# Four chained layers on one core: layer 0 of batch 4 ahead of layer 1 of batch 3, row weights turned over three banks, another order of the last rounds

## Chip, cores and metric

The kernel runs on one core of a Trainium2 chip. The metric is the device time of one execution in microseconds (us). Five instruction streams work side by side and meet at semaphores: TensorE (PE), VectorE (DVE), ScalarE (ACT), GpSimd (POOL) and SyncE (SP), which issues most DMAs. Each stream runs strictly in the order in which it is written.

## What is computed

Eight batches of 128 rows by 512 features go through four layers, and each layer adds to its input. In layer 0 a common base weight, a bias and a rank-16 pair picked by an index are applied; in layers 1 and 2 a 512 by 512 weight picked by an index; in layer 3 a common weight plus a sign matrix made from a 0/1 mask, times a coefficient.

```python
def reference(x, ids_lora, ids_w1, ids_w2, coeff, mask, base_w, base_b, A, B, W1, W2, W3, b3):
    x = x + einsum('bsd,od->bso', x, base_w) + base_b \
          + einsum('bsr,bor->bso', einsum('bsd,brd->bsr', x, A[ids_lora]), B[ids_lora])
    x = x + einsum('bsi,boi->bso', x, W1[ids_w1])
    x = x + einsum('bij,bkj->bik', x, W2[ids_w2])
    x = x + einsum('bsi,oi->bso', x, W3) + b3 \
          + einsum('bsi,bio->bso', x, (2 * mask - 1)) * coeff[:, None, None]
    return x
```

## The kernel before

Below, "layer 1(3)" is layer 1 of batch 3. The batches are independent of one another; within a batch the layers follow one another. PE works on several batches in turn, so that while the result of one layer is moved through ACT and DVE, another batch's products run.

Layers 0 to 2 multiply in a split form: an operand is rounded (hi, on ACT) and its rest is kept (lo = value minus hi, on DVE or POOL), and hi·hi, hi·lo and lo·hi are added up in one PSUM bank. Layer 3 multiplies plain f32.

What stands behind one layer of one batch:
- The activation is turned on PE (`turn`, L794 to L797, called by `x0_turn` to `x3_turn`), rounded on ACT (`x_round` L416, `x3_copy`), and its rest made on DVE (`x_rest` L597).
- A weight of layers 1 and 2 comes from HBM. Most are read in 32-wide blocks and turned on DVE (`w_turn` L602, four instructions of 128x512), rounded on ACT in two halves (`w_round` L426, 128x1024 each), and the rest of each half is made on POOL (`w_rest` L358, 128x1024). The w1 of batches 4 and 6 (`ROWS`, L197) is read in rows instead, and turned on PE (`row_turn` L784), rounded on ACT (`row_round` L436) and its rest made on DVE (`row_rest` L615), in four pieces, all through one PSUM bank (`row_bank` L209): the next piece waits until the last one's rest is made.
- A mask becomes signs times coefficient on ACT (`signs` L466, four instructions a batch, alternating over PSUM banks 0 and 2 of `ps_wt`) and is added to W3 on DVE (`m3_add` L654).
- The results are added to the layer's input on ACT (`x1_out` L461; the base weight holds a diagonal, so that it is only a copy) and DVE (`x2_out` L645, `x3_out` L650, `y_out` L659).
- PE runs `layer0` (L870: half the products, the rank-16 products `h_products`, a turn handed in as `between`, the other half, then `lora_bias`), `layer1` (L884), `layer2` (L899) and `layer3` (L908). Before it opens, layer 0 waits until its PSUM bank is free: for batch 4 and later that is until `x3_out` of batch b-2 has read `ps_20`.

The order of each stream is written out by hand. Batches 0 to 3 start in single lines; from batch 4 on, a loop over rounds t = 4 to 7 (PE L969, DVE L721, ACT L559, POOL L396) issues layers 3(t-3), 2(t-2), 1(t-1) and 0(t). A tail after the loop closes batches 5 to 7. SP issues the loads batch by batch, in a loop of its own (L323), and waits where a buffer is still in use: w1 has two buffers, w2 two, the masks three.

Of the kernel before, what the change touches and what calls it, by code (L numbers as in the profile page):

```python
# [11 lines left out]
P = 128  # L12
# [3 lines left out]
def adapter_chain(nc, x, ids_lora, ids_w1, ids_w2, coeff, mask, base_w, base_b, lora_a, lora_b, w1, w2, w3, b3, out):  # L16
# [12 lines left out]
    with ctx:  # L29
# [146 lines left out]
        def layer0_bank(b):  # L176
            return flat(ps_wt[1]) if b in (2, 3) else ps_20[:]
# [31 lines left out]
        def row_bank():  # L209
            return ps_wt[1][:]  # L210
# [135 lines left out]
        def _(pool):  # L346
# [45 lines left out]
            w1_rest(2, 1)  # L392
            w2_rest(2, 0)
# [12 lines left out]
        def _(act):  # L406
# [123 lines left out]
            units_round(w3_t, W3, range(C // 2, C))  # L530
            w2_round(1, 0)
            w2_round(1, 1)
            act.wait_ge(coeff_ld, 16)
            nc.scalar.activation(coeff_two[:], coeff_all[:], ACT.Copy, scale=2.0).then_inc(coeff_ok, 1)
            nc.scalar.activation(coeff_neg[:], coeff_all[:], ACT.Copy, scale=-1.0).then_inc(coeff_ok, 1)
            act.wait_ge(coeff_ok, 2)
            act.wait_ge(unit_hi, W3 + C)
            signs(0, [0, 1])
            x3_copy(0)
            signs(0, [2])  # L540
            x1_out(2)
            x_round(2, 1)
            signs(0, [3])
            b_round(3)
            x_round(0, 3)
            a_round(3)
            w1_round(2, 0)
            x_round(1, 2)
# [3 lines left out]
            signs(1, range(C))  # L552
            w2_round(2, 0)
            x1_out(3)
            w2_round(2, 1)
            x_round(2, 2)
            w1_round(3, 0)
            w1_round(3, 1)
            for t in range(4, NB):  # L559
# [3 lines left out]
                signs(t - 2, [0])  # L563
# [26 lines left out]
        def _(dve):  # L590
# [117 lines left out]
            dve.wait_ge(bias3_ld, 16)
            y_out(0)
            x_rest(1, 2)  # L710
            x3_out(1)
            h_rest(3)
            m3_add(1, [0, 1])
            w2_turn(2, half[0])
            m3_add(1, [2])
            x2_out(2)
            w2_turn(2, half[1])
            m3_add(1, [3])
            w1_turn(3, half[0])
            w1_turn(3, half[1])  # L720
            for t in range(4, NB):  # L721
# [44 lines left out]
        def _(pe):  # L766
# [17 lines left out]
            def row_turn(b, k):  # L784
                if b in ROWS:
                    n = C * (rows1(b) - 1) + k
                    pe.wait_ge(w1_rows_ld[k], 16 * rows1(b))
                    before(pe, row_lo, n)
                    for c in range(C):
                        part = as_loaded(w1_raw[b % 2])[:, k, c * P:(c + 1) * P]  # L790
                        last = nc.tensor.transpose(row_bank()[:, c, :], part, ident[:])
# [47 lines left out]
            def sweep(dst, a, w, opens=False, closes=False):  # L839
                for c in range(C):  # L840
# [58 lines left out]
            def layer2(b):  # L899
# [5 lines left out]
                pe.wait_ge(*((unit_lo, W2 + C) if b == 0 else (w2_lo_ok, 2 * b)))  # L905
                sweep(layer2_bank(b), x_hi[2], w2_lo, closes=True).then_inc(mm[2], 1)
# [49 lines left out]
            layer1(1)  # L956
            x3_turn(0)
# [61 lines left out]
```

## Time and profile before

| what | value |
|---|---|
| median of 3 runs | 158.02 us (157.5 to 158.62) |
| the profiled execution's own time | 158.24 us |
| its span, first to last instruction | 156.1 us |
| PE busy in the span | 139.2 us (89%) |
| DVE, ACT, POOL busy | 105.2, 96.8, 71.9 us |
| HBM read, written | 30.68 MB, 2.10 MB |
| granted TensorE clock, mean | 0.989 of full speed |

The span leaves out 2.14 us of the execution's own time. The busy time of PE is modelled and counts the end of a matmul that the next one overlaps, so that starts of neighbouring rows tell more of a block's length than busy times do. "[1.06 <-DVE x_n L652]" behind a row is idle time of the engine just before it, and what ended it.

### The profile page before, as it was taken

Reading aid. Unit: us, or ns where it says so; the run is one execution under the profiler, and the core shown is the slowest. Engines: PE = TensorE matmul, PEld = TensorE weight load, DVE = VectorE, ACT = ScalarE, POOL = GpSimd, SP = SyncE. Lnnn points to the kernel's source line nnn. Section 1 sums busy time; section 2 is a strip of 40 time slices with the busy share of each in tenths; the row PEclk is TensorE's granted clock in tenths of the full one; section 3 lists DMA queues with packets and bytes.
Section 4 is the critical chain, followed back from the end, with each engine's and each line's share of the span. In section 5 each row is a group of like instructions: output and inputs, shape, how many; then the busy total and the mean of one; then the engine's idle time right before and its main releaser. Section 6 shows DMA issues by size and latency. Waiting matters only on the chain.

```text
span 156.1 us, 2440 instructions
## 1 busy us (share of the span) xinstructions
PE 139.2 (89%) x700; PEld 103.5 (66%) x700; DVE 105.2 (67%) x175; ACT 96.8 (62%) x149; POOL 71.9 (46%) x46
## 2 busy tenths in 40 slices
PE   6789999999798897886979999999879999998893
PEld 6568877887466772664965877488655875674571
DVE  0378718966829598749464796779464894988721
ACT  4486809687936778944563957595573849657310
POOL 1322211798733839945600469745600489505000
PEclk9999999999999999998799999999999999999999
DMA  5789999999999999999999999999999850010011
GB/s 153 251 275 363 226 231 307 209 289 210 214 315 198 197 210 308 198 265 358 246 206 206 313 251 210 375 274 213 217 333 205 212 191 2 0 67 0 0 71 68
DMA packets 37447, 32.94 MB, mean 211 GB/s; under 512 B 2552, under 2 KB 28152, under 8 KB 37434
## 3 DMA queue, kind: packets, MB, share of 16 engines
q1 hardware_dynamic: 36528, 31.86, 86.3%
q10 hardware_dynamic: 826, 0.66, 1.8%
q0 software_dynamic: 80, 0.26, 0.8%
q8 instruction: 6, 0.10, 0.3%
q14 instruction: 7, 0.06, 0.1%
HBM read 30.68 MB, written 2.10 MB: 210 GB/s over the span
## 4 chain that ended last, share of the span: by engine, by line
SPq 32%; PE 26%; DVE 15%; issue 12%; DMA 7%; ACT 6%; ACTq 0%; DVEq 0%
SPq L269 13%; PE ps L912 10%; DMA w_own<-in_L_cond_weight_dram 6%; SPq L295 5%; DVE w_t L608 5%; SPq L248 3%; DVE m L657 3%; SPq L231 3%; PE ps_xt L796 3%; SPq L240 2%; SPq L257 2%; ACT b_stack L454 2%; PE ps L841 2%; PE ps L834 2%; PE ps L836 2%
## 5 line engine op out<-in xcount | busy, mean ns | idle before, releaser
L361 POOL TENSOR_TENSOR w_lo<-w_t,w_hi 128x1024 fp32r<-128x1024 f32 x23 | 54.5, 2385 | 24.2 <-ACT w_hi L430 24.2
L430 ACT ACTIVATE w_hi<-w_t 128x1024 fp32r<-128x1024 f32 x24 | 25.2, 1058 | 15.9 <-DVE w_t L608 14.3
L599 DVE TENSOR_TENSOR x_lo<-ps_xt,x_hi 128x512 fp32r<-128x512 f32 x24 | 16.4, 685 | 22.8 <-ACT x_hi L419 22.7
L373 POOL TENSOR_TENSOR b_stack<-b_t,b_stack 32x512 fp32r<-32x512 f32 x8 | 12.5, 1566 | 40.6 <-ACT b_stack L454 40.6
L912 PE MATMUL ps<-m,x_t 128*128 128x512 f32 x56 | 26.0, 598 | 0.9 <-ACT x_t L424 0.9
L471 ACT ACTIVATE ps_wt<-m,coeff_neg,coeff_two 128x512 f32<-128x512 int32 x32 | 24.2, 775 | 3.4 <-DVE m L657 2.7
L657 DVE TENSOR_TENSOR m<-ps_wt,w_t 128x512 f32<-128x512 f32 x32 | 21.1, 668 | 4.6 <-ACT ps_wt L471 4.5
L796 PE MATMUL ps_xt<-ident,x_n 128*128 128x128 f32 x128 | 20.0, 281 | 3.6 <-DVE x_lo L599 1.1
L608 DVE STREAM_TRANSPOSE w_t<-w_own 128x512 f32<-128x512 f32 x32 | 20.5, 682 | 2.6 <-DMA w_own<-in_L_cond_weight_dram 2.6
L796 PEld LDWEIGHTS ps_xt<-ident,x_n 128*128 128x128 f32 x128 | 15.3, 145 | 10.0 <-issue 5.6
L419 ACT ACTIVATE x_hi<-ps_xt 128x512 fp32r<-128x512 f32 x24 | 14.2, 595 | 11.3 <-PE ps_xt L796 11.3
L912 PEld LDWEIGHTS ps<-m,x_t 128*128 128x128 f32 x56 | 9.9, 190 | 10.3 <-issue 7.9
L834 PE MATMUL ps<-w_hi,x_hi 128*128 128x512 f32 x32 | 12.8, 399 | 1.0 <-DVE y_n L662 1.0
L836 PE MATMUL ps<-w_hi,x_lo 128*128 128x512 f32 x32 | 12.5, 391 | 0.0
L835 PE MATMUL ps<-w_lo,x_hi 128*128 128x512 f32 x32 | 12.5, 389 | 0.0
L834 PE MATMUL ps<-base_hi,x_hi 128*128 128x512 f32 x20 | 8.9, 444 | 1.8 <-DVE x_n L652 1.6
L608 DVE STREAM_TRANSPOSE w_t<-base_raw 128x512 f32<-128x512 f32 x16 | 10.2, 683 | 0.3 <-DMA base_raw<-in_L_cond_weight_dram 0.3
L454 ACT ACTIVATE b_stack<-b_t 96x512 fp32r<-96x512 f32 x8 | 9.2, 1150 | 0.3 <-DVE b_t L638 0.2
L619 DVE TENSOR_TENSOR w_lo<-ps_wt,w_hi 128x512 fp32r<-128x512 f32 x8 | 5.5, 689 | 4.4 <-ACT w_hi L440 4.4
L836 PE MATMUL ps<-base_hi,x_lo 128*128 128x512 f32 x20 | 8.3, 416 | 0.0
L841 PE MATMUL ps<-w_hi,x_hi 128*128 128x512 f32 x28 | 8.2, 414 | 0.0
L638 DVE STREAM_TRANSPOSE b_t<-b_raw 96x512 f32<-96x512 f32 x8 | 5.6, 697 | 3.8 <-DMA b_raw<-in_L_cond_lora_B_w_dram 3.8
(97 smaller groups left out, 234.7 us busy)
## 6 DMA issues: line engine op xcount, KB each, us to landing
w_own<-in_L_cond_weight_dram SPq DMA_DIRECT2D x40, 256.0 KB, 7.7
m<-in_mask_Bx4096x_ik_dram SPq DMA_DIRECT2D x32, 256.0 KB, 6.1
base_raw<-in_L_cond_weight_dram SPq DMA_DIRECT2D x16, 256.0 KB, 7.7
w_own<-in_L_cond_weight_dram SPq DMA_DIRECT2D x4, 512.0 KB, 6.0
x_n<-in_x_dram SPq DMA_DIRECT2D x7, 256.0 KB, 6.7
out_dram<-y_n SPq DMA_DIRECT2D x7, 256.0 KB, 6.9
base_raw<-_L_cond_base_weight_dram SPq DMA_DIRECT2D x4, 256.0 KB, 4.4
w_raw<-in_L_cond_W_dram SPq DMA_DIRECT2D x4, 256.0 KB, 8.6
```

What stands on the lines that cost most here:

```text
L269: sp.dma_start(dst[q * Q:(q + 1) * Q], src.rearrange("a (k r) i -> (a r) k i", r=Q)).then_inc(s, 16)
L361: nc.gpsimd.tensor_tensor(lo[:, a:e], t_[:, a:e], hi[:, a:e].bitcast(F32), ALU.subtract).then_inc(lo_ok, 1)
L419: nc.scalar.activation(xh(l, b)[:], xt_bank(l)[:], ACT.Copy).then_inc(x_hi_ok[l], 1)
L430: nc.scalar.activation(dst[:, a:e], src[:, a:e], ACT.Copy).then_inc(ok, 1)
L471: nc.scalar.activation(sign_bank(c), mask_raw[b % 3][:, c], ACT.Identity, scale=coeff_two[:, b:b + 1], bias=coeff_neg[:, b:b + 1]).then_in ...
L599: nc.vector.tensor_tensor(xl(l, b)[:], xt_bank(l)[:], xh(l, b)[:].bitcast(F32), ALU.subtract).then_inc(x_lo_ok[l], 1)
L608: nc.vector.transpose(dst[:, c, :].rearrange("p (k j) -> p k j", j=Q), raw[b % 2].rearrange("p k (c j) -> p c k j", c=C)[:, c]).then_inc(t ...
L657: nc.vector.tensor_tensor(m3[b % 3][:, c], sign_bank(c), w3_t[:, c], ALU.add).then_inc(m3_ok, 1)
L796: last = nc.tensor.transpose(xt_bank(l)[:, c, :], rows[:, c * P:(c + 1) * P], ident[:])
L834: nc.tensor.matmul(dst, x_h[:, c], hi[:, c], start=(c == 0), stop=False)
L836: last = nc.tensor.matmul(dst, x_l[:, c], hi[:, c], start=False, stop=(closes and c == C - 1))
L912: last = nc.tensor.matmul(layer3_bank(b), x3_t[b % 2][:, c], m3[b % 3][:, c], start=(c == 0), stop=(c == C - 1))
```

## The change

Nothing is computed otherwise, and no instruction is added or left out. On each engine but SP the same instructions stand in another order, from batch 1's layer 1 on:

- PE: layer 0(4) stood behind layer 1(3) and the first piece of w1(4); now it stands between layer 2(2) and layer 1(3). It writes bank 1 of `ps_wt` and waits for `x1_out(3)` in place of `x3_out(2)`. The pieces of w1(4) are turned between the halves of layer 3(2) and after it, all ahead of layer 2(3). `x3_turn(0)` moves into the middle of layer 1(1), `x0_turn(3)` moves up.
- The pieces of w1(4) and w1(6) go over three PSUM banks (`ROW_BANKS`). A piece waits for the rest of an earlier one only where both use one bank; two of the banks are those of the signs, so PE waits for `m3_add` of an earlier batch, and the signs of the next batch wait for the pieces' rests.
- The last part of `layer2`, the products with w2's rest, waits for each half of that rest apart.
- DVE, ACT and POOL: the loop starts at round 6. In it, w1(t-1) is turned and rounded in round t, and no longer at the end of round t-1; w2(t-1) is turned after `h_rest(t)`, at the end of round t, and no longer between the signs. The tail has its own new order: w1(7) is turned there, w2(7) after layer 3(6)'s first `m3_add`.

```diff
         def layer0_bank(b):
-            return flat(ps_wt[1]) if b in (2, 3) else ps_20[:]
+            return flat(ps_wt[1]) if b in (2, 3, 4) else ps_20[:]
...
-        def row_bank():
-            return ps_wt[1][:]
+        ROW_BANKS = {4: (0, 2, 1, 2), 6: (1, 0, 2, 1)}
+
+        def row_bank(b, k):
+            return ps_wt[ROW_BANKS[b][k]][:]
```

POOL, the rounds:

```diff
-            for t in range(4, NB):
+            for t in range(6, NB):
+                w2_rest(t - 2, 0)
+                w2_rest(t - 2, 1)
+                w1_rest(t - 1, 0)
                 w1_rest(t - 1, 1)
                 b_rest(t)
-                w2_rest(t - 1, 0)
-                w2_rest(t - 1, 1)
-                w1_rest(t, 0)
+            w2_rest(LAST - 1, 0)
+            w2_rest(LAST - 1, 1)
+            w1_rest(LAST, 0)
             w1_rest(LAST, 1)
             w2_rest(LAST, 0)
```

ACT, in `signs` and in the loop:

```diff
+                    if c < 2 and b + 1 in ROW_BANKS:
+                        parts = [k for k in range(C) if ROW_BANKS[b + 1][k] == 2 * c]
+                        act.wait_ge(row_lo, C * (rows1(b + 1) - 1) + parts[-1] + 1)
...
+                w1_round(t - 1, 0)
                 x_round(1, t - 1)
+                w1_round(t - 1, 1)
                 b_round(t)
-                signs(t - 2, range(1, C))
-                w2_round(t - 1, 0)
-                w2_round(t - 1, 1)
+                signs(t - 2, range(C))
                 row_round(t, 0)
                 h_round(t)
-                w1_round(t, 0)
                 x3_copy(t - 2)
-                w1_round(t, 1)
                 row_round(t, 1)
+                w2_round(t - 1, 0)
                 x1_out(t)
                 x_round(2, t - 1)
                 row_round(t, 2)
+                w2_round(t - 1, 1)
```

PE, in `row_turn`, `layer0` and `layer2`:

```diff
-                    before(pe, row_lo, n)
+                    bank = ROW_BANKS[b][k]
+                    if bank in ROW_BANKS[b][:k]:
+                        pe.wait_ge(row_lo, C * (rows1(b) - 1) + ROW_BANKS[b].index(bank) + 1)
+                    elif bank == 1:
+                        pe.wait_ge(x_ok[1], 5)
+                    else:
+                        pe.wait_ge(m3_ok, C * (b - 2) + (C - 1 if bank == 0 else C))
...
-                if b == 3:
+                if b in (3, 4):
                     pe.wait_ge(x_ok[1], b)
-                elif b > 3:
+                elif b > 4:
                     pe.wait_ge(x_ok[3], b - 1)
...
-                pe.wait_ge(*((unit_lo, W2 + C) if b == 0 else (w2_lo_ok, 2 * b)))
-                sweep(layer2_bank(b), x_hi[2], w2_lo, closes=True).then_inc(mm[2], 1)
+                for h, (a, e) in enumerate(halves):
+                    pe.wait_ge(*((unit_lo, W2 + C) if b == 0 else (w2_lo_ok, 2 * b if b == LAST else 2 * b - 1 + h)))
+                    last = sweep(layer2_bank(b), x_hi[2], w2_lo, range(a, e), closes=True)
+                last.then_inc(mm[2], 1)
```

On PE, behind the turn of batch 3's layer 1 input (`x1_n`), before: layer 2(2) into `ps_20`, then layer 1(3) into `ps_31`.

```order
L796 MATMUL ps_xt1<-ident,x1_n 128x128 x4
L841 MATMUL ps_20<-w2_hi,x2_hi 128x512 x4
L841 MATMUL ps_20<-w2_hi,x2_lo 128x512 x4
L841 MATMUL ps_20<-w2_lo,x2_hi 128x512 x4
L834 MATMUL ps_31<-w1_hi,x1_hi 128x512
L835 MATMUL ps_31<-w1_lo,x1_hi 128x512
```

In the changed kernel, at the same place:

```order
L876 MATMUL ps_xt1<-ident,x1_n 128x128 x4
L921 MATMUL ps_20<-w2_hi,x2_hi 128x512 x4
L921 MATMUL ps_20<-w2_hi,x2_lo 128x512 x4
L921 MATMUL ps_20<-w2_lo,x2_hi 128x512 x4
L914 MATMUL ps_wt1<-base_hi,x0_hi0 128x512
L915 MATMUL ps_wt1<-base_lo,x0_hi0 128x512
```

Layer 0(4), which needs the base weight and no loaded weight, has moved ahead of layer 1(3), into a bank of its own.

On DVE, from `x2_out(6)` (`x2_n`) to the next use of the sign banks in round 7 and the tail (`w1_t` and `w2_t` are turned weights of batch 7 and 6 or 7, `h_stack` is `h_rest(7)`), before:

```order
L648 TENSOR_TENSOR x2_n<-ps_31,x1_n 128x4x4x32
L608 STREAM_TRANSPOSE w1_t<-base_raw 128x512 x2
L642 TENSOR_TENSOR h_stack<-ps_lora,h_stack 32x128
L608 STREAM_TRANSPOSE w1_t<-base_raw 128x512 x2
L599 TENSOR_TENSOR x2_lo<-ps_xt1,x2_hi 128x512
L608 STREAM_TRANSPOSE w2_t<-w2_own1 128x512 x2
L657 TENSOR_TENSOR m3_0<-ps_wt0,w3_t 128x512
```

In the changed kernel:

```order
L690 TENSOR_TENSOR x2_n<-ps_31,x1_n 128x4x4x32
L684 TENSOR_TENSOR h_stack<-ps_lora,h_stack 32x128
L650 STREAM_TRANSPOSE w2_t<-w2_own0 128x512 x4
L641 TENSOR_TENSOR x2_lo<-ps_xt1,x2_hi 128x512
L650 STREAM_TRANSPOSE w1_t<-base_raw 128x512 x4
L704 TENSOR_TENSOR y_n1<-ps_31,bias3 128x512
```

Weight turns have moved later: w2(6) stands behind `h_rest(7)`, w1(7) behind that.

On POOL, the last rows from `b_rest(6)` on, before (w2 halves of batch 6 follow `b_rest(7)`, w1(7) follows them):

```order
L373 TENSOR_TENSOR b_stack<-b_t,b_stack 32x512
L361 TENSOR_TENSOR w2_lo<-w2_t,w2_hi 128x1024 x2
L373 TENSOR_TENSOR b_stack<-b_t,b_stack 32x512
L361 TENSOR_TENSOR w2_lo<-w2_t,w2_hi 128x1024 x2
L361 TENSOR_TENSOR w1_lo<-w1_t,w1_hi 128x1024 x2
```

In the changed kernel, the piece ahead of `b_rest(6)`:

```order
L376 TENSOR_TENSOR b_stack<-b_t,b_stack 32x512
L364 TENSOR_TENSOR w2_lo<-w2_t,w2_hi 128x1024 x4
L364 TENSOR_TENSOR w1_lo<-w1_t,w1_hi 128x1024 x2
L376 TENSOR_TENSOR b_stack<-b_t,b_stack 32x512
```

The rests of w1(5) now stand ahead of `b_rest(6)` and behind those of w2(4); after `b_rest(6)` the order is as before.

## Rows read from the trace of the kernel before

**Rows 1.** Stretches: from:to, length, busy time of each engine, granted clock, DMA share.

```profile
62.36:72.20 9.84, 7.01 (x32) 5.13 (x32) 6.62 (x12) 6.65 (x10) 5.84 (x4) 1.00 1.13 263
72.20:91.30 19.10, 17.99 (x85) 13.68 (x86) 12.47 (x22) 11.35 (x18) 6.34 (x4) 0.91 1.13 260
...
96.40:107.20 10.80, 10.74 (x49) 7.59 (x49) 7.33 (x13) 8.29 (x12) 6.00 (x4) 1.00 1.10 294
```

**Rows 2.** PE in order of time, rows with idle time ahead of them.

```profile
40.47 0.65 PE L796 MATMUL ps_xt<-ident,x_n 128*128 128x128 f32 x4 [1.05 <-DVE x_n L648]
...
51.28 0.66 PE L796 MATMUL ps_xt<-ident,x_n 128*128 128x128 f32 x4 [1.06 <-DVE x_n L652]
...
62.36 0.63 PE L796 MATMUL ps_xt<-ident,x_n 128*128 128x128 f32 x4 [1.11 <-DVE x_lo L599]
...
66.73 0.47 PE L834 MATMUL ps<-w_hi,x_hi 128*128 128x512 f32 x1 [0.98 <-DVE y_n L662]
...
70.09 0.66 PE L791 MATMUL ps_wt<-ident,w_own 128*128 128x128 f32 x4 [0.39 <-DMA w_own<-in_L_cond_weight_dram]
72.23 0.47 PE L834 MATMUL ps<-base_hi,x_hi 128*128 128x512 f32 x1 [1.48 <-DVE x_n L652]
...
81.18 0.63 PE L791 MATMUL ps_wt<-ident,w_own 128*128 128x128 f32 x4 [0.93 <-DVE w_lo L619]
...
96.46 0.63 PE L796 MATMUL ps_xt<-ident,x_n 128*128 128x128 f32 x4 [0.36 <-ACT x_t L424]
...
110.63 0.63 PE L791 MATMUL ps_wt<-ident,w_own 128*128 128x128 f32 x4 [0.70 <-DVE w_lo L619]
...
115.48 0.63 PE L791 MATMUL ps_wt<-ident,w_own 128*128 128x128 f32 x4 [0.93 <-DVE w_lo L619]
...
130.67 3.70 PE L912 MATMUL ps<-m,x_t 128*128 128x512 f32 x8 [0.28 <-ACT x_t L424]
```

**Rows 3.** PE in order of time, a stretch with hardly a wait: starts of its blocks.

```profile
91.30 0.47 PE L834 MATMUL ps<-base_hi,x_hi 128*128 128x512 f32 x1 [0.15 <-DVE x_n L652]
...
95.51 0.60 PE L796 MATMUL ps_xt<-ident,x_n 128*128 128x128 f32 x4
...
97.37 3.70 PE L912 MATMUL ps<-m,x_t 128*128 128x512 f32 x8
...
104.09 0.39 PE L834 MATMUL ps<-w_hi,x_hi 128*128 128x512 f32 x1
...
106.82 0.60 PE L791 MATMUL ps_wt<-ident,w_own 128*128 128x128 f32 x4
```

**Rows 4.** SP's semaphore waits; then loads in time: DVE, SP, DMA to landing.

```profile
SPq L299 <- DVE y_n L662: 30.9, 3, 14.4
...
69.61 1.30 DVE L608 STREAM_TRANSPOSE w_t<-w_own 128x512 f32<-128x512 f32 x2 [2.20 <-DMA w_own<-in_L_cond_weight_dram]
...
91.00 3.21 SPq L263 DMA_DIRECT2D w_own<-in_L_cond_weight_dram  x4
...
w_own<-in_L_cond_weight_dram SPq DMA_DIRECT2D x4, 256.0 KB, 6.9
```

**Rows 5.** Groups of instructions: busy us, mean ns of one, idle before.

```profile
L361 POOL TENSOR_TENSOR w_lo<-w_t,w_hi 128x1024 fp32r<-128x1024 f32 x23 | 54.5, 2385 | 24.2 <-ACT w_hi L430 24.2
L430 ACT ACTIVATE w_hi<-w_t 128x1024 fp32r<-128x1024 f32 x24 | 25.2, 1058 | 15.9 <-DVE w_t L608 14.3
...
L608 DVE STREAM_TRANSPOSE w_t<-w_own 128x512 f32<-128x512 f32 x32 | 20.5, 682 | 2.6 <-DMA w_own<-in_L_cond_weight_dram 2.6
```

**Rows 6.** The tail in order of time: DVE, POOL, PE.

```profile
141.06 0.69 DVE L648 TENSOR_TENSOR x_n<-ps,x_n 128x512 f32<-128x512 f32 x1 [1.02 <-PE ps L836]
141.66 1.97 DVE L628 TENSOR_TENSOR w_lo<-w_t,w_hi 128x1024 fp32r<-128x1024 f32 x1
...
140.18 2.37 POOL L361 TENSOR_TENSOR w_lo<-w_t,w_hi 128x1024 fp32r<-128x1024 f32 x1 [5.27 <-ACT w_hi L430]
...
149.76 1.98 PE L928 MATMUL ps<-m,x_t 128*128 128x256 f32 x8
```

More of the change, by code:

```diff
@@ L392, in _ @@
             w1_rest(2, 1)
+            b_rest(4)
             w2_rest(2, 0)
@@ L535, in _ @@
             nc.scalar.activation(coeff_neg[:], coeff_all[:], ACT.Copy, scale=-1.0).then_inc(coeff_ok, 1)
+            units_round(w3_t, W3, range(C // 2, C))
             act.wait_ge(coeff_ok, 2)
@@ L538, in _ @@
             signs(0, [0, 1])
+            w2_round(1, 0)
             x3_copy(0)
+            w2_round(1, 1)
             signs(0, [2])
             x1_out(2)
+            x_round(0, 3)
+            signs(0, [3])
+            a_round(3)
             x_round(2, 1)
-            signs(0, [3])
             b_round(3)
-            x_round(0, 3)
-            a_round(3)
+            x_round(1, 2)
             w1_round(2, 0)
-            x_round(1, 2)
             w1_round(2, 1)
@@ L552, in _ @@
             signs(1, range(C))
+            b_round(4)
+            x1_out(3)
+            x_round(0, 4)
+            x_round(2, 2)
+            a_round(4)
             w2_round(2, 0)
-            x1_out(3)
             w2_round(2, 1)
-            x_round(2, 2)
+            x_round(1, 3)
             w1_round(3, 0)
+            signs(2, [0])
             w1_round(3, 1)
-            for t in range(4, NB):
+            signs(2, [1])
+            h_round(4)
+            x3_copy(2)
+            signs(2, [2, 3])
+            b_round(5)
+            x_round(0, 5)
+            x1_out(4)
+            a_round(5)
+            x_round(2, 3)
+            w2_round(3, 0)
+            row_round(4, 0)
+            row_round(4, 1)
+            w2_round(3, 1)
+            row_round(4, 2)
+            x_round(1, 4)
+            row_round(4, 3)
+            signs(3, range(C))
+            h_round(5)
+            x3_copy(3)
+            w2_round(4, 0)
+            x1_out(5)
+            x_round(2, 4)
+            w2_round(4, 1)
+            for t in range(6, NB):
                 x_round(0, t)
@@ L837, in products, with sweep @@
                 return last
-            def sweep(dst, a, w, opens=False, closes=False):
-                for c in range(C):
+            def sweep(dst, a, w, chunks=range(C), opens=False, closes=False):
+                for c in chunks:
                     last = nc.tensor.matmul(dst, a[:, c], w[:, c], start=(opens and c == 0), stop=(closes and c == C - 1))
@@ L955, in _ @@
             layer2(0)
-            layer1(1)
-            x3_turn(0)
+            layer1(1, lambda: x3_turn(0))
             a_turn(3)
+            x0_turn(3)
             x2_turn(1)
@@ L968, in _ @@
             x2_turn(2)
-            for t in range(4, NB):
-                if t > 4:
-                    x0_turn(t)
-                    a_turn(t)
+            layer3(1)
+            x1_turn(3)
+            layer2(2)
+            layer0(4, lambda: x3_turn(2))
+            layer1(3)
+            x0_turn(5)
+            a_turn(5)
+            x2_turn(3)
+            layer3(2, range(0, C // 2))
+            row_turn(4, 0)
+            row_turn(4, 1)
+            layer3(2, range(C // 2, C))
+            row_turn(4, 2)
+            x1_turn(4)
+            row_turn(4, 3)
+            layer2(3)
+            layer1(4)
+            layer0(5, lambda: x3_turn(3))
+            x2_turn(4)
+            for t in range(6, NB):
+                x0_turn(t)
+                a_turn(t)
                 row_turn(t - 1, 3)
```

116 lines of the change are left out of this document (72 added, 44 removed).

## The prediction

> **What bounds the kernel now.** I read the waits of PE first, because PE is the busiest engine. In the middle of the kernel it stands still seven times: 1.05, 1.06, 1.11, 0.98, 0.39, 1.48 and 0.93 us, 7.0 us together, between 40 and 82 us, and four times later, by 0.36 (behind layer 0(5)), 0.70, 0.93 and 0.28 [rows 2]. Then the stretches: between 62.36 and 72.20 PE is busy for 7.01 of 9.84 us, and in the stretch behind it, 19.10 us long, the granted clock is 0.91, against 1.00 in the other two [rows 1]. At 1.2 GHz for a share f and 2.4 for the rest the mean is 1 - f/2, so f = 0.18, or 3.4 us at half clock, which cost half of that, 1.7 us. The reader is to see a PE that is short of work while a batch's layers wait for one another, and one that runs without a gap from 96.46 to 107 us (10.74 of 10.80 us) once enough batches are open.
>
> Next the loads. The DMA share is above 1 in all three stretches [rows 1], so SP's queue is never empty; and SP waited for a semaphore only at the stores of results (30.9 us in all, behind the last loads) [rows 4]. The loads therefore arrive by a timetable of their own. PE and DVE ran into it once: DVE waited 2.20 us for w2(3) until 69.61 [rows 4], PE 0.39 us for the first piece of w1(4) until 70.09 [rows 2]. SP's order isn't changed and its buffers come free earlier or in time, so I take the arrivals as they were.
>
> Block lengths come from starts of neighbouring rows in the quiet stretch [rows 3]: layer 0 with the turn inside it 4.21 us (91.30 to 95.51), layers 3 and 2 with the turn between them 6.72 us (97.37 to 104.09), layer 1 2.73 us (104.09 to 106.82). The turns of x0 and A take 0.9 us (96.46 to 97.37). They don't change.
>
> **What goes.** Layer 0(4) needs neither w1 nor w2. Ahead of layer 1(3) it fills 4.2 us in which PE had waited for results of batches 2 and 3, and since it writes a bank of its own it no longer waits for `x3_out(2)` (the 1.48 us). w1(3)'s rest, on POOL, then has those 4.2 us to get done. The turns moved up around 40 and 51 us take the waits there: `x3_turn(0)` inside layer 1(1) has work on both sides, and `x2_out(1)` no longer stands behind signs on DVE. The bank rotation takes the 0.93 us, where a piece waited for the last one's rest. I followed PE's list of blocks from 33 us on with these lengths, each DVE and ACT list beside it. Layer 1(2) ends at 54.0 us, layer 2(2) at 63.0, layer 1(3) at about 69.9, and `x2_turn(3)` at 71.3. There the loads just fit: w2(3) is wanted on DVE at 70.8 and came by 69.61 [rows 4], the pieces of w1(4) from 71.3 + two chunks of layer 3(2), 73.0 us. Layers 2(3), 1(4) and 0(5) follow without a gap, and `x2_turn(4)` begins at 86.75 us, against 95.51 [rows 3]. As a sum: the seven waits 7.0 us, 0.15 more for each, as the end of a matmul is counted as busy though the next would have overlapped it, 1.05 us; the half clock 1.7 us; less 0.45 us that layer 2(2) waits for `w2_round(2, 1)` and 0.35 us of `x2_turn(2)` and `x2_turn(3)` behind `x2_out`: 8.95 us, and by the walk 8.75. I take 8.8.
>
> From 96 us on the waits of 0.36, 0.70, 0.93 and 0.28 us go too, with 0.15 each: 2.27 + 0.6 = 2.9 us.
>
> **What comes.** Weights are now turned late, and the way from there is long: four transposes on DVE (0.68 us each, 0.62 from start to start), half a rounding on ACT (1.06 us), half a rest on POOL (2.39 us) [rows 5].
> - Layer 1(5). On DVE w2(4) stands behind `h_rest(5)`, then x rests which wait for ACT, then w1(5). From the end of `h_rest(5)`: two transposes of w2 1.3, ACT's `w2_round`, `x1_out(5)`, `x_round(2, 4)`, second `w2_round`, `x_round(0, 6)` and `a_round` 3.7, rest and A 0.8 (5.8 in all), two transposes of w1 1.25, rounding 1.06, and two halves on POOL 4.8: 12.9 us. PE in that time has 1.3 of layer 0(5), 0.45, 0.8, 6.7 and half of layer 1(5), 1.4: 10.6 us. It waits 2.4 us, 1.4 ahead of the first half and 1.0 ahead of the second. Behind layer 1(5) on PE stand the first piece of w1(6) and layer 0(6), and everything is later by that.
> - Layer 0(7) waits 0.5 us for `x3_out(5)`, which stands behind `b_turn(7)` and a `m3_add` on DVE, and this behind `b_round(7)` on ACT.
> - Layer 1(7). POOL has four halves in a row, w2(6) and w1(7): 1.3 + 1.06 + 4 x 2.39 = 11.9 us from `h_rest(7)`, against 1.3 + 0.45 + 6.7 + 1.4 + 0.4 = 10.2 us of PE: 1.7 us.
> - The end. Before, from the start of `x2_out(7)` to that of the last matmul group, 141.06 to 149.76, 8.7 us [rows 6]. Now w2(7)'s second half is turned only behind `x2_out(7)`: `x2_out` 0.65, two transposes 1.25, `w2_round` 1.0, `x_round(2, 7)` 0.55, its rest 0.65, `last_w2_rest`, four `m3_add` with two signs between 2.85, `x3_out` 0.65, turn and copy 1.35, which is 8.95 us and `last_w2_rest`. That instruction took 1.97 us [rows 6]; two DVE instructions of half its size take 1.36 [rows 5]. In the row, POOL ran a subtraction of the same shape from 140.18 to 142.55, over its first 0.89 us [rows 6]; now POOL is done two us earlier, so I take 1.36 and keep 1.97 for the range. The sum is 10.3 us, 1.6 us more than before.
>
> The Trainium skill, page "SBUF — State Buffer", section "SBUF: two separate sides", says that a VectorE instruction with two SBUF operands and a GpSimd one block each other fully by a lock on a shared port pair. The row fits: 1.97 - 0.89 = 1.08 us after POOL ended. By that rule the end would be 0.3 us shorter than in my sum, with the row's own 1.97 us 0.6 us longer.
>
> The signs' new wait costs nothing: signs of batch 3 stand behind the last `row_round` on ACT, whose rest is 1 us away while PE turns and runs layer 2(3). Splitting the last part of layer 2 costs no matmul. New order and waits on PE's sequencer I price at 0, at most 0.1 us for some ten new places.
>
> **Sum.** 8.8 + 2.9 - 2.4 - 0.5 - 1.7 - 1.6 = 5.5 us. The walk, which also has the gaps too small for a row, gives 5.8, and I take that. From the profiled execution's 158.24 us, 0.2 above the median of the runs: 152.4 us. Bounds of the unknown: +0.6 (`last_w2_rest`), +1 (ten new waits), -0.3, and two us to either side for small waits that a walk doesn't see: 150.6 to 155.
>
> **Rivals.**
> - The loads set the pace. With the loads in the same timetable PE runs 6 to 9 us closer to them: w2(3) has 1.2 us to spare, w1(6)'s first piece, issued at 91.00 and some 7 us on its way [rows 4], is wanted at 99.9 and has 1 to 2. For it: a DMA share above 1. Against: SP never waited for a buffer. If the arrivals slip by 3 us, 2 of them show: 154.4 us. Chance 0.13.
> - POOL becomes the bound. In rounds 6 and 7 its rests come right before their use. If layer 1(5) and layer 1(7) each wait for one half more (2.4 us twice): 157.2 us. Against: 23 rests lie within 0.05 us of 2.39 [rows 5], whatever DVE did beside them. Chance 0.08.
> - Slower: the clock. The new waits at layer 1(5), 2.4 of some 8 us, look like the stretch ahead of the half clock before, 2.83 idle of 9.84 [rows 1]. A us at half clock costs half a us; if it fell there and stayed for over 12 us the whole gain would be gone, and up to `x2_turn(6)`, 22 us on, it would cost 11: 163 us. Against: 3.4 us was all it lasted before, though short waits followed it (0.93 and 0.36 us) [rows 2]. Chance 0.05. One short fall, 1.7 us, stays in my range.
>
> **How the numbers follow.** My forecast, 152.4 us, has 0.74. 1% is 1.6 us, about what a measurement of this kernel can tell from no change. The forecast and the first rival are faster, 0.87; the second is the same, with what is left of the first's upper end, 0.08; the third is slower, 0.05. The range goes from 150.4 to 156.0 us: it takes in the bounds above and the first rival, and leaves out the other two and little at the lower end.
>
> **What would show it.** In the profile after: no idle time on PE of over 0.6 us between 40 and 90 us; clock 1.00 there; layer 3(3) begins some 9 us earlier than 97.37; waits of layer 1(5) and layer 1(7) for POOL's w1 rests of about 2.4 and 1.7 us; `last_w2_rest` at 1.1 to 1.4 us. Wrong it would be if DVE waits for w2(3) or w2(4) by more than 1 us, if PE waits for pieces of w1, or if a clock below 1 stands in a stretch behind 95 us.

## The result and the profile after

| | kernel before | changed kernel |
|---|---|---|
| median | 159.12 us (157.45 to 164.98, 20 runs) | 155.94 us (152.36 to 158.73, 20 runs) |
| profiled execution, its span | 158.24, 156.1 us | 152.36, 150.3 us |
| granted clock of the profiled execution | 0.989 | 1.00 |

The ratio is 0.9701, 95% interval 0.964 to 0.9763: 3% faster, some 4.7 us. It compares only the executions near the fastest of each kernel; the medians of all 20 differ by 3.2 us, 2.0%. The profiled execution came out at the forecast (152.4 us), but it is the fastest of the 20, and the median lies 3.5 us above it, at the upper end of the range. The executions of one kernel spread over 6 to 8 us, more than the change is worth; why, the experiments below look into.

The changed kernel in stretches of the same limits as in [rows 1]:

```profile
62.36:72.20 9.84, 9.71 (x53) 7.79 (x54) 7.11 (x13) 7.99 (x14) 6.35 (x4) 1.00 1.11 290
72.20:91.30 19.10, 19.10 (x96) 13.92 (x95) 15.25 (x27) 12.15 (x20) 8.29 (x4) 1.00 1.11 253
```

PE is busy for 9.71 of 9.84 us (7.01 before) and then without a gap, at a granted clock of 1.00 (0.91 before).

PE in order of time: its rows with idle time from 57 us on (from 33 to 57 us it has none), and the starts of `x2_turn(3)` (70.88), `x2_turn(4)` (86.57), layer 3(3) (87.88) and the last group (143.88).

```profile
59.69 1.16 PE L921 MATMUL ps<-w_hi,x_hi 128*128 128x512 f32 x4 [0.36 <-ACT w_hi L441]
62.43 0.73 PE L921 MATMUL ps<-w_lo,x_hi 128*128 128x512 f32 x2 [0.23 <-POOL w_lo L364]
70.88 0.66 PE L876 MATMUL ps_xt<-ident,x_n 128*128 128x128 f32 x4
86.57 1.04 PE L876 MATMUL ps_xt<-ident,x_n 128*128 128x128 f32 x8
87.88 3.70 PE L995 MATMUL ps<-m,x_t 128*128 128x512 f32 x8
95.96 0.47 PE L914 MATMUL ps<-w_hi,x_hi 128*128 128x512 f32 x1 [1.18 <-POOL w_lo L364]
98.25 0.50 PE L914 MATMUL ps<-w_hi,x_hi 128*128 128x512 f32 x1 [0.67 <-POOL w_lo L364]
116.92 0.47 PE L914 MATMUL ps<-base_hi,x_hi 128*128 128x512 f32 x1 [0.42 <-DVE x_n L694]
129.57 0.47 PE L914 MATMUL ps<-w_hi,x_hi 128*128 128x512 f32 x1 [1.23 <-DVE x_lo L641]
131.87 0.50 PE L914 MATMUL ps<-w_hi,x_hi 128*128 128x512 f32 x1 [0.24 <-POOL w_lo L364]
137.17 1.20 PE L921 MATMUL ps_wt<-w_hi,x_hi 128*128 128x512 f32 x4 [1.27 <-ACT x_hi L430]
142.53 0.66 PE L876 MATMUL ps_xt<-ident,x_n 128*128 128x128 f32 x4 [1.46 <-DVE x_n L694]
...
143.88 1.98 PE L1011 MATMUL ps<-m,x_t 128*128 128x256 f32 x8
```

The eleven waits of [rows 2] are gone, and layer 3(3) begins 9.5 us earlier than in [rows 3]. DVE never waited for w2(3) or w2(4), nor PE for a piece of w1: the signs that the prediction named are there, and of the signs of being wrong none. What is left are the late weights: layer 1(5), two halves (1.18 and 0.67), layer 0(7) (0.42), layer 1(7) (1.23 and 0.24), and the end. The row at 129.57 names DVE's `x_lo`, but that ended at 128.72; what came last was POOL's third half of four in a row:

```profile
122.39 9.43 POOL L364 TENSOR_TENSOR w_lo<-w_t,w_hi 128x1024 fp32r<-128x1024 f32 x4 [5.96 <-ACT w_hi L441]
```

122.39 + 3 x 2.36 = 129.47, a tenth ahead of PE's restart. The tail on DVE, where before had [rows 6]:

```profile
133.64 0.69 DVE L690 TENSOR_TENSOR x_n<-ps,x_n 128x512 f32<-128x512 f32 x1 [1.26 <-PE ps L916]
134.25 1.29 DVE L650 STREAM_TRANSPOSE w_t<-w_own 128x512 f32<-128x512 f32 x2
...
137.75 1.22 DVE L670 TENSOR_TENSOR w_lo<-w_t,w_hi 128x1024 fp32r<-128x1024 f32 x1
```

From `x2_out(7)` to the last group it takes 143.88 - 133.64 = 10.24 us (before 8.7). `last_w2_rest` took 1.22 us (1.14 from start to start), with POOL idle since 135.65.

### The profile page after: what moved, and what is told of

Read it like the earlier page. It is cut to its first block, busy times and chain, and to the rows that moved or that the text cites. A ratio compares the mean times of both kernels' runs of the same rounds, so it can differ in the third digit from the quotient of the medians.

```text
span 150.3 us, 2442 instructions
## 1 busy us (share of the span) xinstructions
PE 137.2 (91%) x700; PEld 102.7 (68%) x700; DVE 106.1 (71%) x175; ACT 96.1 (64%) x149; POOL 71.9 (48%) x46
## 4 chain that ended last, share of the span: by engine, by line
PE 49%; POOL 13%; DVE 12%; DMA 8%; ACT 7%; issue 6%; SPq 1%; ACTq 1%; DVEq 0%; POOLq 0%
POOL w_lo L364 13%; PE ps L921 8%; PE ps L995 7%; PE ps_xt L876 5%; DMA b_raw<-in_L_cond_lora_B_w_dram 5%; PE ps L914 4%; PE ps L916 4%; PE ps L915 4%; DVE w_t L650 3%; DMA base_raw<-_L_cond_base_weight_dram 3%; ACT w_hi L441 3%; PE ps_wt L871 2%; DVE m L699 2%; PE ps_wt L914 2%; PE ps_wt L916 2%
## 5 line engine op out<-in xcount | busy, mean ns | idle before, releaser
L915 PE MATMUL ps<-w_lo,x_hi 128*128 128x512 f32 x32 | 12.5, 391 | 0.0
L914 PEld LDWEIGHTS ps<-w_hi,x_hi 128*128 128x128 f32 x32 | 6.0, 188 | 5.9 <-DVE x_lo L641 1.6
L690 DVE TENSOR_TENSOR x_n<-ps,x_n 128x512 f32<-128x512 f32 x8 | 5.5, 686 | 3.7 <-PE ps L916 3.6
L921 PE MATMUL ps<-w_lo,x_hi 128*128 128x512 f32 x28 | 7.8, 394 | 0.2 <-POOL w_lo L364 0.2
```

The lines of the kernel that those rows point to most:

```text
L914: nc.tensor.matmul(dst, x_h[:, c], hi[:, c], start=(c == 0), stop=False)
L915: nc.tensor.matmul(dst, x_h[:, c], lo[:, c], start=False, stop=False)
L921: last = nc.tensor.matmul(dst, a[:, c], w[:, c], start=(opens and c == 0), stop=(closes and c == C - 1))
```

## The experiments

Two theories stood against each other at first: the order of PE's stream (layer 0(4) as filler, the banks), or the loads. Then it was asked what each part is worth, what the late weights cost, and where the spread comes from.

### 1 and 2: the changed kernel again, and without most mask loads

The first is unchanged. In the second the masks of batches 3 to 7 are not loaded, and the signs use old ones:

```diff
+                if b > 2:
+                    return
...
-                    act.wait_ge(mask_ld[b % 3][c], 16 * (b // 3 + 1))
+                    act.wait_ge(mask_ld[b % 3][c], 16)
+                    before(act, mm[3], b - 2)
```

What the edit reaches is narrower than its name: SP issues the mask of batch 3 behind w2(3) and w1(4) (at 67.02 us in the changed kernel), so that all loads ahead of that are as they were.

> The changed kernel once more, for its spread and for a trace of another execution. Theory L (loads): an execution over 154 us has DVE or PE waiting for loaded weights somewhere between 60 and 105 us, by 1 us or more in all. Theory C (clock): it has none, and its granted clock is under 0.99 with the half-clock stretch behind the waits of layer 1(5) or of the tail. Both: about 0.97 of the kernel before.

> The changed kernel with the mask loads of batches 3 to 7 left out (20 of 32, 5 of 31 MB; their signs are made from what stands in the buffer). Theory L: loads no longer set a pace, so the median falls to the span of the profiled execution or below, 150.5 to 153 us, and the executions lie within 2 us of one another. Theory C: nothing on PE changes, median 154.5 to 157 us with the same spread.

Unchanged: 154.6 us (152.61 to 155.26, 7 runs), ratio 0.9815 [0.9732, 0.9898]; all at a granted clock of 0.999 or more; the profile (span 150.7) has the same waits. The half clock did not make the six of these executions that took over 154 us; what did isn't shown, as the profiled one is the fastest. Without the masks: 153.79 us, ratio 0.9733 [0.9599, 0.9867], span 151.1 us with the same waits on PE; the spread is no smaller (spans 150.3 to 153.4, against 150.7 to 153.2). The median fits neither expectation. DVE waited 2.4 us for weights in the profile of the second, but PE's waits are the same: in these two profiled executions no load holds PE up.

### 3: the kernel before without most mask loads

The same edit in the kernel before.

> The kernel before with the mask loads of batches 3 to 7 left out (20 of 32). If loads make the gaps that the change fills, the gain of the new order goes: 152 to 154 us. If the order makes them, as predicted, only the 2.2 us for w2(3) and 0.4 us for the first piece of w1(4) can go, with at most the half clock behind them: 155 to 157.5 us.

159.48 us, ratio 1.0134 [1.0001, 1.0267]: no gain. PE stands for 2.22 us at 64.21 (DVE `x_lo`) and 1.42 us at 73.98. But the experiment does not decide between order and loads for the gaps ahead of 75 us, since w2(3) is issued at 60.26 and the first mask left out would follow it and w1(4). DVE still waits for w2(3), in its order of time:

```profile
71.36 1.30 DVE L611 STREAM_TRANSPOSE w_t<-w_own 128x512 f32<-128x512 f32 x2 [2.10 <-DMA w_own<-in_L_cond_weight_dram]
...
73.16 0.68 DVE L655 TENSOR_TENSOR x_n<-ps,x_n 128x512 f32<-128x512 f32 x1
```

The row at 73.16 is `x3_out(2)`; it stands behind that turn, and layer 0(4) on PE waits for it:

```profile
73.98 0.47 PE L837 MATMUL ps<-base_hi,x_hi 128*128 128x512 f32 x1 [1.42 <-DVE x_n L655]
```

The kernel before has the same chain, 2.20 us for w2(3) until 69.61 [rows 4], `x3_out(2)` at 71.41, layer 0(4) at 72.23 after 1.48 us [rows 2]. So this gap is a load's, passed on by DVE's order; in experiment 6 it is 0.68 us, where DVE waits 0.79 us for w2(3). The 2.22 us at 64.21 are 1.11 us more than at 62.36 before, and DVE waited 1.37 us in place of 0.26 for w1(3), which it turns just ahead of that `x_lo`. The new order takes the load out of PE's way, as layer 0(4) no longer waits for `x3_out(2)`. That the other gaps ahead of 62 us are the order's is read from the rows, where DVE waits 0.42 and 0.26 us for loads between 33 and 62 us. The half clock came again, at another place:

```profile
62.36:72.20 9.84, 7.97 (x31) 6.25 (x32) 6.58 (x12) 7.31 (x10) 6.46 (x4) 0.83 1.14 237
```

### 4: one bank for the row pieces in the new order

```diff
-        ROW_BANKS = {4: (0, 2, 1, 2), 6: (1, 0, 2, 1)}
+        ROW_BANKS = {4: (1, 1, 1, 1), 6: (1, 1, 1, 1)}
...
```

Each piece waits again for the rest of the one ahead of it.

> The changed kernel with the pieces of w1(4) and w1(6) through one bank again. If the rotation matters as the walk has it: PE waits for row_rest about 1.9 us at w1(4)'s second piece, 0.9 at its fourth, and 2.6 at w1(6)'s fourth, some 4 to 5.5 us more than the changed kernel (1.03 of it). If the rotation is idle time only: within 1 us of it.

161.84 us, ratio 1.0226 [1.0073, 1.0379]: the gain is gone. Whether it is slower than the kernel before is open, as all six executions had a granted clock of 0.979 to 0.989. PE in order of time, the pieces that now wait for the last one's rest:

```profile
78.83 0.63 PE L873 MATMUL ps_wt<-ident,w_own 128*128 128x128 f32 x4 [1.71 <-DVE w_lo L662]
83.11 0.63 PE L873 MATMUL ps_wt<-ident,w_own 128*128 128x128 f32 x4 [1.06 <-DVE w_lo L662]
...
116.03 0.63 PE L873 MATMUL ps_wt<-ident,w_own 128*128 128x128 f32 x4 [2.87 <-DVE w_lo L662]
```

They come to 5.64 us, at the places expected (1.9, 0.9, 2.6). The span is 159.8 us, of which 3.4 were lost at the start, where its granted clock was low: 9 x (1 - 0.62) = 3.4, and its waits at layer 2(2) stand at 63.10 in place of 59.69. The stretches of this kernel and of the changed one:

```profile
8.00:17.00 9.00, 8.26 (x36) 6.63 (x35) 4.86 (x8) 4.29 (x8) 1.97 (x2) 0.62 0.97 318
```

```profile
8.00:17.00 9.00, 8.60 (x60) 7.28 (x61) 7.19 (x12) 7.03 (x13) 1.56 (x1) 1.00 0.97 307
```

36 matmuls against 60 in the same time. 159.8 - 3.4 - 150.3 = 6.1 us for the banks in the new order: the pieces are now packed between the halves of layer 3(2), where one bank makes each stand in the way.

### 5: layer 1(3) ahead of layer 0(4) again

```diff
-            layer0(4, lambda: x3_turn(2))
             layer1(3)
+            layer0(4, lambda: x3_turn(2))
```

> The changed kernel with layer 1(3) and layer 0(4) on PE in the old order, all else as changed (its own bank too). Order theory: layer 1(3) waits for POOL's rests of w1(3), about 2.5 us ahead of its first half and 1 us ahead of its second, layer 2(3) and all behind it are 3 to 3.5 us later: span 153.3 to 154.3 us at full clock (150.3 in the changed kernel). Rival, that the gain there came from the bank (the wait of 1.48 us for x3_out): under 1 us.

159.22 us, ratio 1.0045 [0.9981, 1.011]: the gain is gone. PE, then POOL, in order of time:

```profile
68.21 0.47 PE L914 MATMUL ps<-w_hi,x_hi 128*128 128x512 f32 x1 [2.43 <-issue]
70.51 0.51 PE L914 MATMUL ps<-w_hi,x_hi 128*128 128x512 f32 x1 [0.66 <-POOL w_lo L364]
...
78.01 0.66 PE L876 MATMUL ps_xt<-ident,x_n 128*128 128x128 f32 x4 [0.97 <-DVE x_n L690]
```

```profile
65.76 4.70 POOL L364 TENSOR_TENSOR w_lo<-w_t,w_hi 128x1024 fp32r<-128x1024 f32 x2 [0.76 <-ACT w_hi L441]
```

Layer 1(3) waits for w1(3)'s rest again, as foreseen: the row at 68.21 names no releaser, but POOL's first half is done at 65.76 + 2.35 = 68.11. The 0.97 us for `x2_out(3)` was not foreseen. Span 157.4 us, 2.6 of them lost at the start, which ran at half clock (62.31 in place of 59.69 at layer 2(2)): 157.4 - 2.6 - 150.3 = 4.5 us for this one line, where 3 to 3.5 were expected. The rival, that the bank alone made the gain there, is out: layer 0(4) kept its bank here.

### 6: the kernel before with three banks alone

```diff
-        def row_bank():
-            return ps_wt[1][:]
+        ROW_BANKS = {4: (1, 0, 1, 2), 6: (1, 0, 2, 1)}
+
+        def row_bank(b, k):
+            return ps_wt[ROW_BANKS[b][k]][:]
...
```

The pieces and the signs wait for these banks as in the changed kernel.

> The kernel before with nothing changed but the three banks for the pieces of w1(4) and w1(6). If the rotation is worth the waits that the trace of before shows, 0.93, 0.70 and 0.93 us go: span 153 to 154.5 us at the clock of before (156.1). If it is worth as much as in the changed kernel (one bank there cost 6 us once the half clock at the start is taken off): 150 to 151 us. If something else is late at the same places: no gain.

156.54 us, ratio 0.9812 [0.9739, 0.9885]; the waits of 0.93, 0.70 and 0.93 us for `w_lo` are gone, 1.05 and 1.06 stay. Where the clock was 0.999 or more the spans are 151.9 to 154.9 us (median 153.8 of 4), those of the kernel before 154.3 to 158.9 (156.3 of 19) and those of the changed kernel 150.3 to 154.1 (152.4 of 11). So banks alone are worth 2.5 to 3 us, some two thirds of the whole change, but loosely: the changed kernel measured again had a ratio of 0.9815 (experiment 1). Since the order with one bank gives nothing (experiment 4), and both together give 3.9 to 4.7 us, the two do not add up: each takes away waits that the other would leave.

### 7 and 9: the weights of the last rounds earlier

w1(5) ahead of the x rests, w2(6) ahead of `h_rest(7)`, w2(7) ahead of `x2_out(7)`, `b_turn(7)` a round earlier, the last rest of w2(7) on POOL; on DVE:

```diff
+            w1_turn(5, half[0])
             x_rest(2, 4)
+            w1_turn(5, half[1])
             x_rest(0, 6)
...
+            w2_turn(6, half[0])
             h_rest(7)
+            w2_turn(6, half[1])
...
+            w2_turn(7, half[1])
             x2_out(7)
             m3_add(6, [3])
             m3_add(7, [0])
             x_rest(2, 7)
-            last_w2_rest(1)
```

> The changed kernel with the weights of rounds 6 and 7 and of the tail turned earlier on DVE (w1(5) ahead of the x rests, w2(6) ahead of h_rest(7), w2(7) ahead of x2_out(7)), b_turn(7) a round earlier, and the last rest of w2(7) on POOL. If the late weights are what PE waits for from 90 us on: layer 1(5) waits 0.8 to 1.5 us in all (1.9 in the changed kernel), layer 0(7) does not wait, layer 1(7) waits under 1 us, and from x2_out(7) to the last matmul group 7 to 8 us pass (10.2): span 145 to 147 us. Rival, that POOL is the bound there: layer 1(7) and layer 2(7) wait for its rests as long as before, 149 to 151 us.

> The same kernel as in the run on earlier weights, to measure it with more runs. Theory (late weights cost the new order what its waits at layers 1(5), 0(7), 1(7) and the end show, 4 to 5 us): executions with the granted clock at 1.00 have spans of 146 to 148 us, ratio to before 0.93 to 0.95, and PE waits for weights behind 90 us come to under 1 us together. Rival (the few runs of it were good luck, and POOL still bounds rounds 6 and 7): spans of 149.5 us and more at clock 1.00, ratio 0.96 or more.

150.81 us (148.69 to 160.62, 6 runs), ratio 0.9469 [0.9233, 0.9705], and again 150.17 us (147.66 to 153.73, 6 runs), ratio 0.9428 [0.9233, 0.9623]: faster than the kernel before, and where the clock was 0.998 or more all seven spans (145.5 to 149.4 us) lie below those of the changed kernel (150.3 to 155.6). PE in the second run, span 146.3 us:

```profile
94.77 0.47 PE L937 MATMUL ps<-w_hi,x_hi 128*128 128x512 f32 x1 [0.17 <-POOL w_lo L364]
97.07 0.50 PE L937 MATMUL ps<-w_hi,x_hi 128*128 128x512 f32 x1 [0.67 <-POOL w_lo L364]
100.44 0.66 PE L894 MATMUL ps_wt<-ident,w_own 128*128 128x128 f32 x4 [1.71 <-DMA w_own<-in_L_cond_weight_dram]
128.59 0.47 PE L937 MATMUL ps<-w_hi,x_hi 128*128 128x512 f32 x1 [0.17 <-issue]
130.89 0.50 PE L937 MATMUL ps<-w_hi,x_hi 128*128 128x512 f32 x1 [0.24 <-POOL w_lo L364]
```

The waits of layers 1(5) and 1(7) shrink from 3.32 to 1.25 us, and those of layer 0(7) and of the end are gone, though POOL does one half more: POOL is not what bounds rounds 6 and 7, and PE waits 1.08 us for it in all. Now a load shows, 1.71 us for the rows of w1(6), so that the waits behind 90 us are 2.96 us and not under 1; of the spans at a clock of 1.00, 145.5, 146.3, 147.0 and 149.4 us, two lie in the expected 146 to 148. In the first of the two runs the start was 2.3 us late (span 147.7).

### 8: filler on PE at the start

```diff
-            units_turn(base_raw, BASE, lambda k: (base_diag_ok, k + 1))
+            for k, n in enumerate((2, 6, 4, 2)):
+                units_turn(base_raw, BASE, lambda k: (base_diag_ok, k + 1), [k])
+                for _ in range(n):
+                    nc.tensor.transpose(ps_xt[1][:, 0, :], ident[:], ident[:])
```

> The changed kernel with 14 more transposes on PE between the first units of the base weight (5 to 9 us), into a bank not yet in use. If the executions above 154 us come from the half clock in the first 20 us, its clock is 1.00 in all of them, the median is 152.5 to 154 and the spread under 2 us. If the arrival of the first loads makes them, the spread stays 152.4 to 156 us at a clock of 1.00.

154.07 us (152.84 to 160.49, 6 runs), ratio 0.9769 [0.9558, 0.998]. Four executions had a clock of 0.999 or more (spans 150.9 to 153.0), two 0.989 (156.5 and 158.5), so the first expectation failed: the filler does not keep the half clock away in every execution. Whether those two had it at the start isn't shown, as neither was profiled, and on the loads the experiment decides nothing.

### 10: only the end of the changed kernel

```diff
-            m3_add(LAST - 1, [1])
             w2_turn(LAST, half[0])
-            m3_add(LAST - 1, [2])
-            x2_out(LAST)
+            m3_add(LAST - 1, [0])
+            x3_out(LAST - 1)
+            m3_add(LAST - 1, [1, 2])
             w2_turn(LAST, half[1])
+            x2_out(LAST)
...
-            last_w2_rest(1)
...
```

ACT's roundings and signs follow in the same order, and POOL makes the last rest.

> The kernel after with its end alone changed: w2(7)'s first half turned one m3_add earlier, its second half ahead of x2_out(7) on DVE, its rest on POOL in place of last_w2_rest on DVE. Theory (the end is bound by what DVE has to do behind x2_out(7)): without two transposes and last_w2_rest, 1.25 + 1.14 us, between them, from x2_out(7) to the last matmul group takes 7.9 to 8.8 us instead of 10.24, and the span is 1.4 to 2.3 us below 150.3 to 150.9 us at clock 1.00. Rival (PE and POOL bound the end, since POOL is only done with w1(7) at 131.8 us and w2(7)'s second half would follow at 136.6): layer 2(7) now waits for POOL by about 1 us, and the span changes by under 0.5 us.

153.54 us (150.5 to 156.08, 4 runs), ratio 0.9615 [0.9408, 0.9822]. From `x2_out(7)` at 139.03 to the last group at 146.51 it takes 7.48 us, 2.76 less than in the changed kernel and less than the expected 7.9 to 8.8, with no wait for POOL: the end was bound by what DVE did there, as the theory had it. The profiled span, 152.9 us, missed the expected 148 to 149.5; the fastest execution had 148.5. This execution shows why. PE, and DVE, in order of time:

```profile
62.19 1.17 PE L924 MATMUL ps<-w_hi,x_hi 128*128 128x512 f32 x4 [1.67 <-ACT w_hi L442]
...
100.16 0.47 PE L917 MATMUL ps<-w_hi,x_hi 128*128 128x512 f32 x1 [2.23 <-POOL w_lo L364]
...
105.06 0.66 PE L874 MATMUL ps_wt<-ident,w_own 128*128 128x128 f32 x4 [0.93 <-DMA w_own<-in_L_cond_weight_dram]
122.32 0.47 PE L917 MATMUL ps<-base_hi,x_hi 128*128 128x512 f32 x1 [0.42 <-DVE x_n L698]
```

```profile
45.96 1.31 DVE L654 STREAM_TRANSPOSE w_t<-w_own 128x512 f32<-128x512 f32 x2 [1.85 <-DMA w_own<-in_L_cond_weight_dram]
57.26 1.30 DVE L654 STREAM_TRANSPOSE w_t<-w_own 128x512 f32<-128x512 f32 x2 [1.56 <-DMA w_own<-in_L_cond_weight_dram]
74.39 1.31 DVE L654 STREAM_TRANSPOSE w_t<-w_own 128x512 f32<-128x512 f32 x2 [1.39 <-DMA w_own<-in_L_cond_weight_dram]
89.53 2.49 DVE L654 STREAM_TRANSPOSE w_t<-w_own 128x512 f32<-128x512 f32 x4 [1.10 <-DMA w_own<-in_L_cond_weight_dram]
```

DVE waited five times, 6.6 us, for weights (four of the rows are shown) that the changed kernel's profile never waited for, though up to there the order is the same, and layer 0(7) begins at 122.32, 5.4 us later than at 116.92: 5.4 - 2.8 is the 2.6 us by which the span is longer. SP issued the same store (batch 1's result) 7.2 us apart, in this kernel and in the changed one:

```profile
87.93 1.31 SPq L302 DMA_DIRECT2D out_dram<-y_n  x1
```

```profile
80.72 1.26 SPq L302 DMA_DIRECT2D out_dram<-y_n  x1
```

and between 33 and 62.36 us the DMAs moved 219 GB/s here, 250 there (last column; the DMA share ahead of it is above 1.1 in both):

```profile
33.00:62.36 29.36, 27.42 (x131) 19.23 (x131) 22.41 (x37) 22.25 (x35) 18.90 (x11) 1.00 1.14 219
```

```profile
33.00:62.36 29.36, 28.77 (x135) 20.50 (x134) 24.71 (x41) 22.06 (x35) 20.46 (x11) 1.00 1.13 250
```

### 11 and 12: the kernel before, two more profiles

No edit.

> The kernel before, unchanged, for a second profile of it. Theory that the half clock behind 72 us came from the order: clock 0.91 in the stretch behind the waits of layer 1(3) again, about 1.7 us lost there, span 156 us. Rival, that it comes in some executions only: the same waits of 1.05, 1.06, 1.11 and 0.98 us on PE, but clock 1.00 behind them and a span of 154.4 to 155 us.

> The kernel before, unchanged, a third profile, with the same two expectations as the second: from the order, clock 0.91 behind the waits of layer 1(3) and a span of 156 us; in some executions only, clock 1.00 there and 154.4 to 155 us.

Spans 157.4 and 158.6 us. In the first the half clock lies ahead of 62 us (first row, of experiment 11); in the second the clock was 1.00 in every stretch (second row, of 12), behind waits of 2.05 us at 65.24 and 1.00 us at 69.61.

```profile
33.00:62.36 29.36, 26.32 (x120) 18.63 (x119) 20.05 (x34) 19.45 (x30) 16.93 (x10) 0.94 1.13 228
```

```profile
72.20:91.30 19.10, 15.41 (x82) 11.16 (x81) 12.63 (x22) 10.54 (x18) 6.17 (x3) 1.00 1.14 262
```

So the rival is right about the clock and wrong about the span: at full clock the third profile is the longest. Its loads were late: DVE waited 5.1 us for `w_own`, against 2.6 in the first profile, 2.37 of them for w2(3):

```profile
72.65 1.30 DVE L608 STREAM_TRANSPOSE w_t<-w_own 128x512 f32<-128x512 f32 x2 [2.37 <-DMA w_own<-in_L_cond_weight_dram]
```

This is 3 us later than the 69.61 of [rows 4], and PE's waits of 2.05 and 1.00 us just ahead of it add up to 1 us more than there. That the late loads make the whole difference is read from these waits and not tested.

## Why the prediction was right or wrong

| step | predicted | in the changed kernel's profile |
|---|---|---|
| `x2_turn(4)` begins | 86.75 us | 86.57 us |
| `x2_turn(3)` begins | 71.3 us | 70.88 us |
| layer 2(2) waits for `w2_round(2, 1)` | 0.45 us | 0.36, then 0.23 for POOL |
| layer 1(5), 0.15 added to each wait | 2.4 us | 1.18 + 0.67 + 0.3 = 2.15 us |
| layer 0(7) | 0.5 us | 0.42 + 0.15 = 0.57 us |
| layer 1(7) | 1.7 us | 1.23 + 0.24 + 0.3 = 1.77 us |
| the end, from `x2_out(7)` | 10.3 us | 10.24 us |
| `last_w2_rest` | 1.36 us | 1.14 us start to start |

The mechanism held in the main: PE was short of work in the middle, layer 0(4) is the filler (experiment 5), the pieces need their three banks (experiment 4), the gain is partly given back by weights that are turned late (experiments 7, 9 and 10). `last_w2_rest` was priced at two transposes of half its size, 1.36 us, another kind of instruction; 1.97 - 0.89 = 1.08 us of [rows 6], what was left of it once POOL had ended, is nearer to the measured 1.14. By the lock of the Trainium skill's page "SBUF — State Buffer", section "SBUF: two separate sides", it had to shrink so once POOL was idle, and the trace agrees.

That the median fell inside the range is luck in part. It is 155.94 us, and the range ends at 156.0. Even the five of the 20 executions with a mean clock of 0.998 or more have a median of 154.28, 1.9 us above the forecast. The range itself isn't what the bounds give: added up they reach from 150.1 to 156.0 us, not from 150.6 to 155, and the wait of layer 1(5) is 12.9 - 10.6 = 2.3 us, not 2.4.

Three steps failed.

- **The half clock, 1.7 us.** The sum counted it as something that the old order causes and the new one takes away. Over the three profiles of the kernel before it came at 72 to 91 us, ahead of 62 us, and not at all. Where the mean clock of an execution was 0.998 or more, spans of the kernel before run from 154.3 to 158.9 us (median 156.2 of 20), those of the changed kernel from 150.3 to 155.6 (median 152.4 of 12). That is 3.8 us, and the sum without this term is 5.8 - 1.7 = 4.1. The measured ratio, 4.7 us, lies above both and below 5.8, the medians' 3.2 us below both. Whether the new order meets the half clock less often is open: no profile of it or of its variants showed one between 17 and 90 us, but only some of the timed executions were profiled.
- **"I take the arrivals as they were."** They are no timetable: the same store was issued 7.2 us apart in two executions of the same order (experiment 10). With early loads the forecast is met to 0.1 us; with late ones the rival in which the loads set the pace, given 0.13, is what happens, and cost 5.4 us in that execution where it was priced at 2. Late loads and the half clock are what can raise the median above 152.4: 15 of the 20 timed executions had a mean clock of 0.976 to 0.989, which is up to 1.7 to 3.7 us by 155 x (1 - clock). How much each did is open, as only the fastest of the 20 was profiled. What makes the loads slow stays open too: the masks left out in experiment 2 stand behind the loads in question.
- **"PE and DVE ran into it once."** PE's wait for the loads was read as the 0.39 us at 70.09. The 1.48 us ahead of layer 0(4) were w2(3)'s as well, by way of `x3_out(2)` (experiment 3). The sum took no harm, as the new order takes that wait away whatever it was for.

The terms of the sum are no prices of single edits. The bank rotation takes away 0.93, 0.70 and 0.93 us of the old order, 3.0 us with 0.15 for each; alone it gave 2.5 to 3, in the new order some 6 (experiments 6 and 4). The forecast came out since the walk followed the whole order.

The other two rivals did not come about. POOL as the bound had layers 1(5) and 1(7) each wait for one half more, 2.4 us; they waited as forecast, and experiments 7 and 9 gave POOL a half more and were faster. A clock that falls at layer 1(5) and stays would stand in the rows behind 91 us; the changed kernel's clock is 1.00 there.

## What to carry to other kernels

Follow the whole order of the engine that is short of work, with block lengths from quiet stretches; that gave the checkpoints to a few tenths, while prices of single edits did not add up. Before a term is booked as a gain, look at a second and third profile of the same kernel: a low clock or a late load in one of them may belong to that execution. When filler closes the gaps, look next for the operands prepared just in time: turning the last weights earlier brought another 2 to 3%, by the ratios to the kernel before. And a wait that names an engine may be a load's: look at what stood ahead of the awaited instruction on that engine.

## What was not expected of the hardware

- The first matmuls' clock differs between executions of the same work. The same four matmuls of layer 0's start, in the changed kernel and in experiment 7:

```profile
9.40 1.17 PE L921 MATMUL ps<-base_hi,x_hi 128*128 128x512 f32 x4 [0.39 <-issue]
```

```profile
10.89 2.05 PE L944 MATMUL ps<-base_hi,x_hi 128*128 128x512 f32 x4 [0.20 <-issue]
```

  2.05 against 1.17 us (1.84 against 1.01 to the next row's start), half clock against full, although the granted clock of experiment 7's stretch, 8 to 17 us, reads 1.00. In the profiles of experiments 4 to 7 the start is 2.3 to 3.4 us late, of which 0.8 to 1.5 us lie ahead of layer 0, where PE also waits for the base weight. PE was busy for 5.2 to 5.7 of the first 8 us in these four and for 5.3 to 6.5 in the others. The Trainium skill's page "TensorE: Matmul & The Clock Gate", section "What's actually happening", has it that the start at low clock differs between runs of one kernel, and the traces agree; it puts the cost below 1% of a typical kernel's span, and here 3.4 of 159.8 us are 2.1%.
- The loads' rate at a DMA share above 1.1 was 218 to 250 GB/s from 33 to 62 us (experiment 12, changed kernel), though SP's order of requests is the same.
- DVE's subtraction of two SBUF operands, 128x1024: 1.22 us with POOL idle, 1.97 beside a POOL subtraction [rows 6].
